# Loading each row of adjacency blocks in four pieces instead of one

## What was changed

`load_row` issues four loads for a row, of 12, 12, 12 and 13 blocks (1536, 1536, 1536 and 1664 bytes per partition), on the same queue and with the same semaphore, and TensorE waits for the sum of all four. The waits ahead of a row's load, the slots and the order stay.

```diff
         row_in = [sem(f"row{u}_in") for u in range(SLOTS_2)]
+        PIECES = [range(u * NT // 4, (u + 1) * NT // 4) for u in range(4)]
+        ROW_IN = 16 * len(PIECES)
...
                     if t >= SLOTS_2:
                         sp.wait_ge(sums_done, step_of_tile[t - SLOTS_2] + 1)
-                    sp.dma_start(slots[u].bitcast(U8), adjacency[t:t + 1, :, :].rearrange("a p n -> (a p) n"))\
-                      .then_inc(row_in[u], 16)
+                    for piece in PIECES:
+                        lo, hi = piece[0] * P, piece[-1] * P + P
+                        sp.dma_start(slots[u][:, lo:hi].bitcast(U8),
+                                     adjacency[t:t + 1, :, lo:hi].rearrange("a p n -> (a p) n")).then_inc(row_in[u], 16)
...
                         if first + t < NT - 2:
-                            pe.wait_ge(row_in[(first + t) % SLOTS_2], 16 * ((first + t) // SLOTS_2 + 1))
+                            pe.wait_ge(row_in[(first + t) % SLOTS_2], ROW_IN * ((first + t) // SLOTS_2 + 1))
...
                                 if b == 0:
-                                    pe.wait_ge(row_in[first + t], 16)
+                                    pe.wait_ge(row_in[first + t], ROW_IN)
```

## The computation

```python
def _gcn_conv(x, src, dst, W, b, n):
    h = x @ W                                   # 128 -> 16 features, then 16 -> 128
    deg = segment_sum(ones_like(dst), dst, n)
    dinv = where(deg > 0, rsqrt(deg), 0.0)
    norm = dinv[src] * dinv[dst]
    msg = h[src] * norm[:, None]
    out = segment_sum(msg, dst, n)
    return out + b

# layer 0: message passing with edge_attr_128, update, layer norm, relu, added to x
h = maximum(_layernorm(x), 0.0)
h = relu(_gcn_conv(h, src, dst, W1, b1, n))
x = x + _gcn_conv(h, src, dst, W2, b2, n)
```

## Baseline

| | |
|---|---|
| time, median of 3 | 2210.41 us |
| time of the profiled execution | 2217.97 us, its span 2216.3 us |
| granted TensorE clock, mean | 0.932 of full speed |
| TensorE busy | 84% |
| VectorE / ScalarE / GpSimd busy | 67% / 46% / 70% |
| HBM read, written | 275.83 MB, 46.54 MB |
| issues of whole rows in the span | 47, of 784.0 KB |
| first and last issue of a row (L479) | about 2056.6 us and 2170.5 us from the start |

### One profiled run, no edit

How to read it: one execution, slowest core, us unless ns; L and a number is a source line. 1 busy time by engine, 2 the same in 40 slices (tenths; PEclk the granted TensorE clock), 3 DMA queues, 4 the chain that set the end, 5 groups by cost and what they waited for, 6 DMA issues and landing times.

```text
span 2216.3 us, 53529 instructions
## 1 busy us (share of the span) xinstructions
PE 1870.1 (84%) x16237; PEld 1423.8 (64%) x16237; DVE 1477.6 (67%) x7387; ACT 1021.7 (46%) x2333; POOL 1542.1 (70%) x1588
## 2 busy tenths in 40 slices
PE   4599888888988888898988989888988888889776
PEld 3277666666666666666766666666666666666665
DVE  6587767666666766766776776766776767766621
ACT  5065544544544554554554545544544545544200
POOL 1777777777777777777777777777777777777001
PEclk9799999999998999999999999998999999999988
DMA  7345444444445445445445445445446446445993
GB/s 194 100 141 142 124 132 133 120 129 138 126 123 144 132 117 158 122 133 147 126 134 147 132 127 158 127 135 160 121 137 167 118 137 171 122 131 155 341 372 112
DMA packets 277666, 326.03 MB, mean 147 GB/s; under 512 B 157831, under 2 KB 214216, under 8 KB 277249
## 3 DMA queue, kind: packets, MB, share of 16 engines
q1 hardware_dynamic: 225018, 216.33, 32.4%
q0 software_dynamic: 51024, 105.73, 17.6%
q10 hardware_dynamic: 1332, 0.48, 0.1%
HBM read 275.83 MB, written 46.54 MB: 145 GB/s over the span
## 4 chain that ended last, share of the span: by engine, by line
POOL 62%; issue 21%; PE 8%; DMA 4%; DVE 2%; SPq 1%; POOLq 0%; ACT 0%; DVEq 0%; ACTq 0%
POOL work L529 62%; DMA work<-y_table,src_rows 3%; PE cell_banks L1417 2%; PE bank L1240 2%; DMA fields<-spare 1%; PE bank L1417 1%; PE cell_banks L1249 1%; PE bank L1450 1%; PE bank L1232 1%; PE bank L1262 1%; SPq L395 0%; POOLq L527 0%; PE bank L1353 0%; SPq L397 0%; DVE col_sums L997 0%
## 5 line engine op out<-in xcount | busy, mean ns | idle before, releaser
L529 POOL DMA_INDIRECT work<-y_table,src_rows x1563 | 1524.5, 975 | 524.4 <-issue 469.2
L1240 PE MATMUL bank<-work,wu_cat 128*128 128x512 f32 (+1 forms) x782 | 466.7, 681 | 236.3 <-DMA work<-y_table,src_rows 233.2
L706 DVE TENSOR_SCALAR cell_hot<-cell_key,cell_of 128x392 bf16<-128x392 f16 x2352 | 646.8, 328 | 19.4 <-PE cell_banks L1249 12.9
L1110 ACT ACTIVATE cells<-cell_banks 128x784 fp8e4<-128x784 f32 x392 | 323.1, 824 | 602.2 <-PE cell_banks L1249 602.2
L1232 PEld LDWEIGHTS bank<-wm_bot,work 128*128 128x128 f32 x3126 | 449.6, 207 | 207.4 <-issue 207.4
L1249 PE MATMUL cell_banks<-cell_hot,low_hot 128*128 128x392 bf16 x2352 | 481.9, 343 | 22.8 <-DVE low_hot L709 22.8
L709 DVE TENSOR_SCALAR low_hot<-iota_b,keys 128x128 bf16<-128x128 bf16 x2352 | 481.7, 274 | 0.0
L1232 PE MATMUL bank<-wm_bot,work 128*128 128x128 f32 x3126 | 449.7, 291 | 0.0
L1096 ACT ACTIVATE msgs<-bank 128x512 f32<-128x512 f32 x391 | 233.7, 598 | 445.2 <-PE bank L1240 443.2
L1262 PEld LDWEIGHTS bank<-hot,msgs 128*128 128x128 f32 x3126 | 408.3, 194 | 30.8 <-issue 5.8
L1262 PE MATMUL bank<-hot,msgs 128*128 128x48 f32 x3126 | 390.3, 268 | 1.4 <-DVE aggT L720 1.4
(11 more groups left out here) (244 smaller groups left out, 1186.6 us busy)
## 6 DMA issues: line engine op xcount, KB each, us to landing
work<-in_edges_T SPq DMA_DIRECT2D x195, 512.0 KB
adjacency<-cells SPq DMA_DIRECT2D x47, 784.0 KB
work<-y_table,src_rows POOLq DMA_INDIRECT x1563
keys<-fields SPq DMA_DIRECT2D x784, 4.5 KB
work<-adjacency SPq DMA_DIRECT2D x15, 784.0 KB, 9.9
aggT<-adjacency SPq DMA_DIRECT2D x9, 784.0 KB, 9.5
spare<-adjacency SPq DMA_DIRECT2D x9, 784.0 KB, 10.0
hT<-adjacency SPq DMA_DIRECT2D x8, 784.0 KB, 8.9
```

Source lines behind the costliest of these rows:

```text
L529: pool.indirect_dma_start(gathered[n][:, t, :], None, y_table[:, :], bass.IndirectOffsetOnAxis(ap=src_rows[:, q, n * GT + t:n * GT + t + 1 ...
L706: dve.tensor_scalar(cell_hot[:, w % HB, t, :], cell_key[:, :], cell_of[:, q, w, t:t + 1], None, ALU.is_equal)
L1110: act.activation(cells[:, q, :, 2 * p:2 * p + 2, :].rearrange("p a w d -> p w a d"), pair.rearrange("p w (a d) -> p w a d", d=SUB), ACT.Co ...
L1240: pe.matmul(pm[n % 2][:, 0:c * D], ident, gathered[n][:, 0:c, :].rearrange("p t f -> p (t f)"), start=False, stop=True).then_inc(joined, 1)
```

## Expected

The prediction took TensorE to be bound by row loads from 2109 to 2170 us. Slower packets (2.8 us) and issue (up to 5.8 us, or hidden) made 3 to 4 us more likeliest: 2214 us, range 2207 to 2224 us.

## Timing with the edit

The edit hardly moved the run time (-0.28%).

| | before | after |
|---|---|---|
| time, median | 2210.93 us (6 runs, 2205.35 to 2214.33) | 2204.38 us (6 runs, 2202.18 to 2208.72) |
| ratio | | 0.9972, 95% interval 0.9960 to 0.9984 |
| the profiled execution, its span | 2217.97 us, 2216.3 us | 2205.94 us, 2204.3 us |

The four pieces made the kernel 0.28% faster, about 6.5 us. The forecast was 2214 us, with 2207 to 2224 us as its range.

What follows compares the result with a forecast made beforehand.

Steps and rivals of the forecast that it cites:

- TensorE waits for the rows: From 2109 to 2170 us TensorE runs dry seven times, 14.5 us in all, waiting for adjacency rows at 1.92 us each.
- A slower load moves the end nearly one for one: From 2109 to 2170 us, with 29 rows to bring, any slowing of their loads delays the end almost equally.
- The rate of 1568-byte packets: For the 29 rows, shorter packets move at 399 GB/s, not 419: 2.01 us a row, 2.8 us more.
- The time of four issues: On SyncE's queue a row takes 1.8 to 2.1 us to issue; at the upper end 5.8 us come on.
- SyncE is held back by full queues: From 2109 to 2170 us quicker issue brings nothing, as full queues hold SyncE: four issues took 12.40 us.
- Before 2109 us nothing is lost: Ahead of the loaded stretch, rows land before they are needed, so the change costs nothing there.
- The strongest way to the other side: 1.5 KB packets interleave better with output stores, move 3% faster, give back 1.7 us over 29 rows: 2206 us; faster 0.13.

## Afterwards

### Why the prediction was wrong

**The main cause.** While the adjacency rows are loaded, TensorE is held up by its own program, which is fetched in blocks of 16,384 bytes through the same DMA engines, and not by the rows: each pause ends 2.2 to 2.6 us after the start of such a block. Without the loads of the rows from the 19th on the second convolution behind its first sums takes 70.1 us in place of 90.6, and TensorE has no such pause: that is what the loads cost there. With four issues per row the program comes sooner, its blocks 5.35 us apart in place of 6.28, and the stretch takes 86.5 us. The likeliest reason is the shorter queue: four issues slow SyncE so much (five rows take 12.2 us to issue where they took 2.7) that 1.6 rows of data are in flight (issued and not yet landed) on average in place of 4.3. That a short queue brings a fetch sooner is seen in single fetches across these kernels (below); that it is the whole of this change's gain isn't shown.

**"TensorE waits for the rows."** This is the step that failed. The 14.5 us of idle time were rightly read off as seven waits, but given to the rows because the DMA engines were full meanwhile. The trace named no DMA as their releaser, only "issue"; six of the seven fell inside rows (after 28 of 49 matmuls, say), where the program has no wait; and the rows of all seven had been complete for 23 to 30 us. The timeline of TensorE showed the counts before the change, and the forecast didn't use them.

**"A slower load moves the end nearly one for one."** Wrong with it. The rows did come slower, one per 2.41 us in place of 2.19, and the last landed 72.6 us after the issue of the 19th in place of 65.5; the kernel still became faster. Before the change every row of this stretch was there 18.8 us early or more, and after it still 7.7 us or more, so the slower loads themselves cost nothing. There is a limit: when at most two whole rows were allowed in flight, a row took 2.96 us, TensorE did wait for rows, and the kernel took 2225.2 us against 2210.8.

**The rate of 1568-byte packets.** The mechanism was right: 2.01 us a row was the estimate, and where rows land back to back after the change (the second to the sixth) they are 1.97 to 2.02 us apart, against 1.90 before. It was a term of a path that doesn't set the end.

**The time of four issues.** 1.8 to 2.1 us per row were foreseen. Four issues took 1.9 us, and with the longer issue that runs whenever a block of TensorE's program is moved (0.95 to 1.91 us in place of 0.44) it was 2.4 us (12.23 us for five rows). It was counted as a loss of up to 5.8 us, and the kernel gained: the slow issue keeps the queue short. The number of pieces agrees with this. Two and three pieces are issued faster than a row moves, keep 4.0 and 3.1 rows in flight, and gave 0.9995 and 0.9997 of the time before, no gain; only four, with 1.6 rows, gave 0.9972. Packets of 896 bytes with one issue per row, 3.6 rows in flight, made it slower, 1.0026, so short packets alone aren't the reason. And with halves of a row capped at three in flight, 1.1 rows, the fetch came 1.4 to 1.9 us after TensorE resumed where uncapped halves took 3.4 to 4.0 us; that kernel lost its gain, and more, since its rows came late. No kernel whose queue was kept short by a wait became faster.

**"SyncE is held back by full queues."** Wrong: of the 12.40 us that four issues took, SyncE stood 9.8 us ahead of the third, waiting for TensorE to free a slot, and TensorE in these 12.40 us paused for 2.1 and 3.0 us for its program.

**"Before 2109 us nothing is lost."** Nothing was lost, but 3.4 us were won there, from the last gather to the first sums (38.5 to 35.1 us). Pauses without a releaser fall from 3.3 to 0.6 us in it, and the granted clock is 0.95 in place of 0.91. With whole rows up to the 18th and pieces only from there, this stretch took 39.8 us while the later one stayed short at 84.7 us, and the kernel took 2207.1 us, 0.9989 of before (0.9976 to 1.0003). That points to a gain in both parts, but each stretch rests on one trace, and kernels with the same code there took 37.7 to 39.8 us.

**The strongest way to the other side** was named as packets of 1.5 KB that move faster. They moved slower, 364 against 419 GB/s in a loaded stretch; the other side came by a way that wasn't thought of.

**What stays open.** How a DMA engine makes the fetch wait. The time from resuming to the next fetch grows with the row data in flight at that moment. Of the 82 fetches timed in ten kernels, nine had at most 1.3 rows in flight, and eight of these took 1.4 to 2.1 us (the ninth 3.0); 29 had 1.4 to 2.2 rows and took anything from 1.8 to 4.3 us; 44 had 2.3 rows or more, and none took under 3.1 us. The Trainium skill, "DMA: Bandwidth & Descriptors", section "Queues, rings and completion order", has an engine take its queues in turn and drain some 9 to 17 descriptors of one before it switches. By that, an estimate from the page and the 42 ns of a packet, a fetch behind 896-byte packets would wait 0.4 to 0.7 us; the run shows 3.8 us from resuming against some 1.8 us with little queued, so the trace doesn't bear this out as the whole story. Also not settled is whether four small pieces have a share of their own beside the short queue: with 1.9 or 2.0 whole rows in flight a fetch took 2.7 to 4.3 us, with 1.3 to 2.0 rows in small pieces 1.8 to 3.8 us, and no run held the same queue with both.

### What to carry to other kernels

When an engine pauses inside a run of instructions that has no wait in it, with no releaser, look at the packets that carry its program: a program of short unrolled instructions (127 pairs of weight load and matmul in some 3.6 us here) is itself a stream, and bulk loads on the same DMA engines can starve it. Loads that come far ahead of need are then worth trying with less in flight: here 1.6 rows on average with slow issues gained 0.3%, where 4.3 was too many and waits that held it at 1.1 or 1.5 rows made the data late. Before pricing a slower load, check by its landings how early it is.

### What was not expected of the hardware

- Loads of 32 partitions x 6272 bytes, four to a row, moved 246 GB/s against 383 for one load of 128 partitions with the same packet length; a packet took 400 ns in place of 251, and a row 3.5 us in place of 2.2.
- One block of TensorE's program takes the engines 1 us of transfer, but under a full queue comes up to 4.7 us after TensorE resumes, and TensorE runs on 2.2 to 2.6 us after the block's start. Idle DMA engines hide all of it: with the rows not loaded the blocks were 3.9 us apart and TensorE did not pause in that stretch.
- SyncE's issues are held up too: after the change, from the 19th row on, each of the twelve blocks of TensorE's program was moved during one issue that took 0.95 to 1.91 us, where the other 104 took 0.44 us on average.
- Packets of 6272, 1568 and 896 bytes took 251, 69 and 42 ns under load, near a straight line with some 7 ns per packet at zero length (69 - 1568 x (251 - 69) / (6272 - 1568) = 8 ns; 42 - 896 x (69 - 42) / (1568 - 896) = 6 ns).
